# A transformer layer on one core: attention output normalised features first and moved by DMA, x read transposed, four banks shared

**Trace summary.** One profiled execution on the slowest core, in us unless ns is written; L12 is line 12 of the kernel. 1 busy time (PEld: TensorE's weight loads), 2 busy tenths in 40 slices (PEclk: granted clock), 3 DMA queues, 4 the chain that ended last, 5 costly groups with the idle time before them and its releaser, 6 DMA issues.

```text
span 2667.9 us, 51959 instructions
## 1 busy us (share of the span) xinstructions
PE 2490.2 (93%) x17044; PEld 1245.8 (47%) x17044; DVE 2042.1 (77%) x6827; ACT 1889.9 (71%) x4356; POOL 908.5 (34%) x1747
## 2 busy tenths in 40 slices
PE   4379999999999999999999999999999999999894
PEld 3234445445454544444454444445444544444333
DVE  2267788788887878888787888878788888889763
ACT  3156777777777777777777777777777777777673
POOL 1122233233433323343333334333333443324233
PEclk8799999999999999999999999999999999999997
DMA  2563664556556455655645565465556546554401
GB/s 75 102 116 79 112 128 68 132 104 113 107 104 139 71 131 102 117 107 104 136 75 131 98 125 103 101 136 79 131 95 135 96 98 136 80 122 66 94 17 60
DMA packets 266286, 275.26 MB, mean 103 GB/s; under 512 B 87329, under 2 KB 204194, under 8 KB 266018
## 3 DMA queue, kind: packets, MB, share of 16 engines
q1 hardware_dynamic: 266018, 271.93, 52.7%
HBM read 169.61 MB, written 100.66 MB: 101 GB/s over the span
## 4 chain that ended last, share of the span: by engine, by line
PE 71%; ACT 12%; DVE 9%; issue 3%; DMA 2%; SPq 1%; POOL 1%; ACTq 0%; DVEq 0%; POOLq 0%
PE a_pv L874 18%; PE a_s L855 17%; PE a_bank L887 14%; PE a_bank L920 6%; ACT a_probs L981 5%; DVE a_masked L1064 4%; PE a_bank L940 4%; PE a_bank L925 4%; PE a_bank L959 3%; ACT f_x L1018 2%; PE a_bank L903 2%; DVE p_left L1102 2%; PE a_bank L896 1%; ACT f_scaled L1023 1%; DMA p_x<-L_attn_batch 1%
## 5 line engine op out<-in xcount | busy, mean ns | idle before, releaser
L981 ACT ACTIVATE a_probs<-a_s 128x512 f32<-128x512 f32 (+3 forms) x3072 | 1405.7, 493 | 461.9 <-PE a_s L855 435.3
L1064 DVE CUSTOM_DVE_ANT_0 a_masked<-a_bank,w_causal 128x128 f32<-128x128 f32 (+3 forms) x2048 | 905.0, 485 | 160.9 <-PE a_bank L887 151.0
L855 PE MATMUL a_s<-a_q,a_k 99*128 99x512 bf16 (+3 forms) x3072 | 996.1, 330 | 10.3 <-ACT a_probs L981 5.6
L887 PE MATMUL a_bank<-a_k,a_q 96*128 96x512 bf16 (+3 forms) x3072 | 790.5, 327 | 36.8 <-DMA a_q<-scratch_qk 22.1
L1069 DVE TENSOR_REDUCE a_row_part<-a_bank 128x1 f32<-128x512 f32 x1024 | 666.8, 683 | 195.5 <-PE a_bank L887 192.6
L1171 POOL TENSOR_SCALAR_AFFINE_SELECT a_probs<-a_probs 128x512 f32<-128x512 f32 x512 | 327.6, 640 | 1077.1 <-ACT a_probs L981 1076.7
L874 PE MATMUL a_pv<-a_probs,a_v 128*32 128x512 f32 (+3 forms) x6144 | 655.6, 499 | 4.8 <-POOL a_probs L1171 3.5
L855 PEld LDWEIGHTS a_s<-a_q,a_k 99*128 99x128 bf16 x3072 | 290.6, 97 | 629.4 <-ACT a_probs L981 434.9
L887 PEld LDWEIGHTS a_bank<-a_k,a_q 96*128 96x128 bf16 x3072 | 290.9, 98 | 223.7 <-DVE a_row_max L1064 24.0
L920 PE MATMUL a_bank<-p_xt,w_qk 128*128 128x256 f32 x1024 | 272.0, 390 | 19.8 <-DVE p_left L1102 11.7
L1199 POOL TENSOR_TENSOR p_parts<-p_left,p_parts 128x256 bf16<-128x256 f32 x256 | 171.1, 670 | 320.2 <-ACT p_parts L1002 320.2
(11 more groups left out here) (101 smaller groups left out, 1957.8 us busy)
## 6 DMA issues: line engine op xcount, KB each, us to landing
scratch_qk<-p_parts SPq DMA_DIRECT2D x96, 512.0 KB, 4.4
a_k<-scratch_qk SPq DMA_DIRECT2D x384, 128.0 KB, 6.2
a_q<-scratch_qk SPq DMA_DIRECT2D x384, 128.0 KB, 6.8
p_x<-L_attn_batch SPq DMA_DIRECT2D x32, 512.0 KB, 4.0
scratch_v<-p_v SPq DMA_DIRECT2D x32, 512.0 KB, 3.5
a_vin<-scratch_v SPq DMA_DIRECT2D x64, 256.0 KB, 9.6
scratch_out<-a_out_n SPq DMA_DIRECT2D x128, 128.0 KB, 3.0
f_x<-L_attn_batch SPq DMA_DIRECT2D x32, 512.0 KB, 4.2
```

The source lines that it names most:

```text
L855: nc.tensor.matmul(s_ps[(HG * s + h) % S_BANKS][:, 0:cols], k_stack[buf][0:STACK, h, kt * P:(kt + 1) * P], q_stack[buf][0:STACK, h, first: ...
L887: last = nc.tensor.matmul(into[:, i * n:(i + 1) * n], q_stack[buf][0:ROWS, h0 + i, qt * P:(qt + 1) * P], k_stack[buf][0:ROWS, h0 + i, k0:k ...
L981: nc.scalar.activation(probs[s % PROBS][:, h, 0:cols], s_ps[(HG * s + h) % S_BANKS][:, 0:cols], ACT.Exp, scale=SCALE).then_inc(exp_done, 1)
L1064: last = nc.vector.tensor_tensor_reduce(out=masked[job.bank][:, i * cols:(i + 1) * cols], in0=from_bank[:, i * cols:(i + 1) * cols], in1=W ...
```

**Starting point.**

| engine | busy us | share of the span |
|---|---|---|
| TensorE (PE) | 2490.2 | 93% |
| weight loads (PEld) | 1245.8 | 47% |
| VectorE (DVE) | 2042.1 | 77% |
| ScalarE (ACT) | 1889.9 | 71% |
| GpSimd (POOL) | 908.5 | 34% |
| share of 16 DMA engines, hardware queue | | 52.7% |

**Computes.**

```python
def sn_dense(x, W, u, sigma_param):          # W scaled by sigma_param / (v W u2), v and u2 from u
    return x @ (sigma_param[0] / sigma * W)

def attention(batch):
    q, k, v = split(sn_dense(batch, W_qkv, u_qkv, sigma_qkv))      # 16 heads each
    att = einsum('bhqd,bhkd->bhqk', q, k) * 16 ** -0.5
    att = softmax(where(causal == 0, big_neg, att), axis=-1)
    x = einsum('bhqk,bhkd->bhqd', att, v)                          # heads joined: b, n, 256
    return sn_dense(x, W_proj, u_proj, sigma_proj)

def ffn(x):                                   # weight (256, 256)
    x_q = clip(x / input_scale, -448, 448)
    x_dq = x_q.astype(float8_e4m3fn).astype(float32) * input_scale
    return einsum('bsi,oi->bso', x_dq, weight_fp8 * weight_scale) + bias

x = layernorm(x + attention(x))
x = layernorm(x + ffn(x))
```

**Patch.**

- x comes a second time from the host, transposed; two halves `p_xt0` and `p_xt1` are loaded straight into the layout of the projection. The transposes and copies of x go.
- The output stays features first. By transfers, one line of sums per head is spread to 32 partitions (`sum_move`), VectorE inverts it (`inverse`), it is stored to memory (`inv_store`) and read back to the 16 partitions of each head (`inv_load`); GpSimd multiplies (`normalise`), and four transfers put the result into the projection's operand (`o_move`). The transposes of the output, both, its copy, the store to memory and the load from it go. The table NORMALISE says after which step of a group each event stands (-1: of the group before; second number 1: upper half).
- The feed-forward bias is added by GpSimd to x1 in float32 (`f_bias`) and not by a matmul.
- All four banks are used in turn by all jobs. The order of the slots of a batch is changed.

```diff
-X_BANK = (0,)
-M_BANK = (1, 2, 3)
+X_BANK = (0, 1, 2, 3)
+M_BANK = (0, 1, 2, 3)
+NORMALISE = {9: [("sum_move", 0, 1)], 11: [("inverse", 0, 1)], 0: [("inv_store", -1, 1)],
+             1: [("inv_load", -1, 1), ("sum_move", -1, 0)], 2: [("inverse", -1, 0)],
+             3: [("normalise", -1, 1), ("inv_store", -1, 0)], 5: [("o_move", -1, 1), ("inv_load", -1, 0)],
+             7: [("normalise", -1, 0)], 8: [("o_move", -1, 0)]}
@@ attention_jobs
-    out.insert(MAXIMA_LATE + 3, Event("out", 0, 1, 0, 0.9, M_BANK))
-    out.insert(8, Event("out", -1, 0, 0, 0.9, M_BANK))
@@ group_events, at the end of each step s
         out.append(Event("gap", u, 1))
+        out += [Event(kind, u + du, c) for kind, du, c in NORMALISE.get(s, ()) if not (first and du < 0)]
@@ full_script
-    slots = front0 + p0[:10] + front1[:2] + back0 + front1[2:] + p0[10:] + p1[:8] + back1 + p1[8:]
+    slots = front0 + p0 + back0 + front1 + p1 + back1
@@ sync
-                    if e.kind == "out":
-
-                        sp.wait_ge(free[job.bank], job.after)
...
+                    if e.kind == "sum_move":
+
+                        sp.wait_ge(evacuated, 2 * group + 1 - x + 1)
+                        wait_past(sp, inv_ready, 2 * group - x)
+                        for head in range(HG):
+                            sp.dma_start(sums[x][32 * head:32 * head + 32, :],
+                                         out_t[x][32 * head + HD:32 * head + HD + 1, :]).then_inc(sums_moved[x], 16)
+                    if e.kind == "inv_store":
+
+                        sp.wait_ge(inv_ready, 2 * group + 1 - x + 1)
+                        sp.dma_start(S["inv"][group, x].rearrange("(p f) -> p f", p=P), inv_sum[x][:]
+                                     ).then_inc(inv_stored[x], 16)
+                    if e.kind == "inv_load":
+
+                        sp.wait_ge(inv_stored[x], 16 * (group + 1))
+                        if group:
+                            sp.wait_ge(normalised, 2 * group - x)
+                        else:
+                            sp.wait_ge(inv_cleared, 2)
+                        for head in range(HG):
+                            sp.dma_start(inv_wide[x][32 * head:32 * head + HD, :],
+                                         S["inv"][group, x, head * HALF:(head + 1) * HALF].partition_broadcast(HD)
+                                         ).then_inc(inv_loaded[x], 16)
+                    if e.kind == "o_move":
+
+                        sp.wait_ge(normalised, 2 * group + 1 - x + 1)
...
+                        for head in range(HG):
+                            row = g % 2 * GD + head * HD
+                            sp.dma_start(f_o_t[to_batch % 2][row:row + HD, g // 2, x * HALF:(x + 1) * HALF],
+                                         out_t[x][32 * head:32 * head + HD, :]).then_inc(o_moved[x], 16)
@@ tensor
-                    if e.kind == "out":
...
-                    if e.kind == "p_xt":
...
-                    if e.kind == "f_ot":
...
+                    if e.kind == "f_pj":
+                        b, at = it + u, (1 - h) * HALF + x * P
                         if x == 0:
+                            pe.wait_ge(o_moved[1 - h], head_moves * NG * (b + 1))
                         for c in range(KC):
-                            last = nc.tensor.matmul(into[:, 0:D], f_o_t[:, c, x * P:(x + 1) * P], W["proj"][:, c, :],
+                            last = nc.tensor.matmul(into[:, 0:D], f_o_t[b % 2][:, c, at:at + P], W["proj"][:, c, :],
                                                     start=c == 0, stop=c == KC - 1)
@@ f_ff
-                        nc.tensor.matmul(into[:, 0:D], W["ones_b"][:], W["bias3"][:], start=True, stop=False)
@@ scalar, evacuate
                         act.wait_ge(values_done, NS * group + LAST[x] + 1)
-                        if not start_of_all:
-
-                            act.wait_ge(inv_ready, 2 * group + 1 - x)
+                        wait_past(act, o_moved[x], head_moves * group)
                         nc.scalar.activation(out_t[x][:], pv_ps[:], ACT.Copy).then_inc(evacuated, 1)
@@ vector
-                    if e.kind == "out":
...
+                    if e.kind == "inverse":
+                        dve.wait_ge(sums_moved[x], head_moves * (group + 1))
+                        wait_past(dve, inv_stored[x], 16 * group)
+                        nc.vector.reciprocal(inv_sum[x][:], sums[x][:]).then_inc(inv_ready, 1)
@@ gpsimd
+                    if e.kind == "normalise":
+                        pool.wait_ge(inv_loaded[x], head_moves * (group + 1))
+                        nc.gpsimd.tensor_tensor(out_t[x][:], out_t[x][:], inv_wide[x][:], ALU.mult
+                                                ).then_inc(normalised, 1)
+                    if e.kind == "f_bias":
+
+                        pool.wait_ge(scaled_ready, 2 * n + x + 1)
+                        nc.gpsimd.tensor_tensor(x1[h][:, piece, :], x1[h][:, piece, :],
+                                                W["bias"][:].unsqueeze(1).to_broadcast([P, 2, D]), ALU.add
+                                                ).then_inc(x1_biased, 1)
```

More of the change, by code:

```diff
@@ L16 @@
 from contextlib import ExitStack
-from dataclasses import dataclass
+from dataclasses import dataclass, replace
 FP32 = mybir.dt.float32
@@ L125, in _ @@
                     sp.dma_start(scal[:, i:i + 1], A[name].partition_broadcast(P)).then_inc(loaded, 16)
[L126 to L132, removed]
+                sp.dma_start(W["bias"][:], A["bias"].partition_broadcast(P)).then_inc(loaded, 16)
             @block.gpsimd
@@ L356, in lay_jobs @@
         while todo and jobs_spent * steps_cost <= steps_spent * jobs_cost:
[L357 to L363, removed]
+            e = todo.pop(0)
             jobs_spent += e.cost
@@ L419, in project_items @@
     slots = []
[L420 to L424, removed]
     for i in range(NG * 2):
-        pe = Event("p_qk", ahead, i, h, 0.95, fills, needs=xt_last)
+        pe = Event("p_qk", ahead, i, h, 0.95, fills)
         slots.append([pe, Event("p_hi", ahead, i, h, needs=pe), Event("p_left", ahead, i, h, needs=pe),
                       Event("p_mid", ahead, i, h, needs=pe), Event("p_lo", ahead, i, h)])
-    slots[-1].append(Event("p_store_qk", ahead, 0, h))
     for t in range(HT):
@@ L432, in project_items @@
         slots.append([pe, Event("p_v_copy", ahead, t, h, needs=pe)])
+    slots[-3].append(Event("p_store_qk", ahead, 0, h))
     slots[-1].append(Event("p_store_v", ahead, 0, h, needs=pe))
+    slots[-1].append(Event("p_load", ahead + 1, 0, h, needs=pe))
     return slots
@@ L443, in finish_items @@
     front, back = [], []
[L444 to L448, removed]
     adds = []
     for t in range(HT):
-        pe = Event("f_pj", ahead, t, h, 0.95, fills, needs=ot_last)
+        pe = Event("f_pj", ahead, t, h, 0.95, fills)
         front.append([pe, ev("f_add1", t, pe)])
@@ L458, in finish_items @@
         [ev("f_stats1", HT - 1, adds[-1])],
[L459 to L460 removed]
+        [ev("f_aggr1")],
+        [ev("f_norm1")],
         [ev("f_x1", 0), ev("f_x1", 1)],
@@ L463, in finish_items @@
         [ev("f_scale", 0), ev("f_scale", 1)],
[L464 to L468, removed]
+        [ev("f_clip", 0), ev("f_clip", 1), ev("f_and", 0), ev("f_and", 1)],
+        [ev("f_magic", 0), ev("f_magic", 1)],
+        [ev("f_push", 0), ev("f_push", 1)],
+        [ev("f_pull", 0), ev("f_pull", 1)],
+        [ev("f_bias", 0), ev("f_bias", 1)],
     ]
@@ L490, in beside, with full_script @@
 def beside(slots, *chains):
[L492 to L495, removed]
+    for chain, at in chains:
+        for i, events in enumerate(chain):
+            slots[min(at + i, len(slots) - 1)] += events
     return slots
-def full_script(p_ahead, f_ahead, fills):
+def full_script(p_ahead, f_ahead, fills, carried):
     p0, p1 = (project_items(p_ahead, h, fills) for h in range(2))
@@ L504, in full_script, with one_batch_back, finish_script @@
     front1, middle1, back1, after1 = finish_items(f_ahead, 1, fills)
-    slots = front0 + p0[:10] + front1[:2] + back0 + front1[2:] + p0[10:] + p1[:8] + back1 + p1[8:]
[L506 to L512, removed]
+    slots = front0 + p0 + back0 + front1 + p1 + back1
+    mid0_at, after0_at = len(front0), len(front0 + p0 + back0)
+    mid1_at = after0_at + len(front1)
+    beside(slots, (carried, 0), (middle0, mid0_at), (after0, after0_at), (middle1, mid1_at))
+    slots[-3].append(Event("f_load", f_ahead + 1, 0, 0, needs=front1[-1][0]))
+    return slots, after1
+def one_batch_back(chain):
+    return [[replace(e, u=e.u - 1) for e in events] for events in chain]
 def project_script(ahead, fills):
     slots = project_items(ahead, 0, fills) + project_items(ahead, 1, fills)
-    slots[0].insert(0, Event("p_load", ahead, 0, 0))
     return slots
-def finish_script(ahead, fills):
+def finish_script(ahead, fills, carried=()):
     front0, middle0, back0, after0 = finish_items(ahead, 0, fills)
```

(69 more changed lines are left out.)

92 lines of the change are left out of this document (27 added, 65 removed).

**After the run.** The kernel now needs 22.6% more time.

The kernel with the change took 3280.46 us (median of 4 runs, 3277.39 to 3283.2) against 2675.92 us before (median of 4 runs). The ratio is 1.226, with a 95% interval from 1.224 to 1.229: 605 us slower. The forecast was slower too, but 2980 us and at most 3120.

The account below looks back on a forecast made before the run. TensorE was taken to set the pace in the middle (98.7% busy). 2677 - 210 saved + 540 of TensorE standing = 3007 us, less some absorbed by banks: 2980 us, between 2760 and 3120.

Parts of the forecast that it names:

- the chain's timing: Per group, VectorE waits some 12 us for sums behind queued loads; TensorE stands about 9 us, 540 us in all.
- the saving of 210 us: In the middle of the kernel, taking transposes and bias matmuls off TensorE saves at most 245 us, counted as 210.

**Why the forecast had the right mechanism and too short a time.**

**The main cause.** The change puts a chain of dependent transfers in the queue that also issues every load, in order. In each of the 64 groups the queue waits for the stored inverses, which land behind about 1.75 MB of loads (twelve of 128 KB and one of 256 KB), 15 us into the group; only then does it issue the other half's sums, for which VectorE has been waiting. VectorE stood 627.9 us in all for its reciprocals, and TensorE stood 450 us for banks that VectorE had to read (240.1 and 209.8), where in the kernel before all its waits for VectorE came to 37 us. With the store, load, move and reciprocal of the chain put at other steps, and all else left as the change has it, the kernel took 2701.79 us instead of 3280.46: the places and the order of the transfers and of those who wait for them are worth 579 of the 605 us lost.

**Held: the chain's timing.** The forecast said that the inverses are stored about 15 us into the group, the sums land at about 23, VectorE waits 12 us, the banks let TensorE run on for 2 to 3 us, and TensorE then stands 9 us. In the group whose loads begin at 1295.67 us it was 15.3, 20.8 (the reciprocal starts at 1316.45), 9.53, 2.7 and 7.74 us. TensorE's idle time rose by 556 us; 540 had been forecast. That this sum met so well is in part luck: some 500 us of the rise are waits for VectorE, and 66 are the wait for the shift (a small transfer, made from the row maxima, that the next group's first scores read), which the forecast did not have. With the sums moved ahead of the queue's own wait alone the kernel took 2984.68 us, 296 less, and VectorE then still waited about 4.8 us a time for sums that stood behind the loads. So both parts of the delay are shown, the wait inside the queue and the loads ahead in it. The Trainium skill, DMA: Bandwidth & Descriptors, section "Queues, rings and completion order", says that each DMA engine consumes descriptors in ring order and that the write to the semaphore lands only after every earlier write of that engine; the 9.2 us landing of an 8 KB store behind the loads agrees, against a smallest of 1.4 us.

**Failed: the saving of 210 us, the first term of the sum.** The forecast took off 210 us for the transposes and the bias matmuls, and put nothing for the low clock after each wait. But TensorE's busy time did not fall at all, it rose by 57 us. With both terms as measured, 556 us more idle and 57 more busy, the sum is the difference of the two profiled spans, 613 us. The term was wrong in two ways:

- It was too large from the start. It was read from the busy times of four groups of rows (195.8 us) and idle time before them (48.8 us, of which 42.4 are three waits for x to load; 10.7 of that kind are left). Yet the matmuls overlap, and the busy times of all groups of the kernel before add to 3365 us where TensorE as a whole is busy 2490. In the timeline of the kernel before (start and length in us) a bias matmul of 0.27 us moves the next start by 0.11, and four transposes of 0.60 by 0.44:

```profile
1324.26 0.60 PE L932 MATMUL a_bank<-w_ident,f_o 128*128 128x128 f32 x4
1324.70 0.38 PE L855 MATMUL a_s<-a_q,a_k 99*128 99x512 bf16 x1
...
1331.52 0.27 PE L956 MATMUL a_bank<-w_bias,w_ones_b 128*128 128x256 bf16 x1
1331.63 0.82 PE L959 MATMUL a_bank<-w_ffn,f_xqt 128*128 128x256 bf16 x6
```

  By such steps, 0.43 to 0.59 us for each of 256 sets of four transposes and 0.11 for each of 128 bias matmuls, the work taken off is worth about 135 us; this is an estimate from a few places of the trace.
- The clock was left out. TensorE's standing lets the granted clock fall to 1.2 GHz, and the work after the wait runs slow: 634 ns for scores that take 382 ns at 2.4 GHz. Over the run the mean clock is 0.887 against 0.977. The groups that stay have the same counts of matmuls, and their busy times together rose by 190 us, or 6% (3169.6 to 3359.6). Between the change and the same work with its waits moved away (clock 0.952), TensorE's busy time differs by 118 us (2547.5 and 2429.4) on top of 463 us of idle time (734 and 271); together they are the difference of the spans, 581 us. How much of the 118 is the clock alone was not separated. The Trainium skill, TensorE: Matmul & The Clock Gate, section "HAM oscillation — how this bites in real kernels", describes this pattern, a kernel whose TensorE waits for transfers again and again and starts cold each time; the trace agrees, with 0.50 from 1316 to 1320 us.

No gain in time ever showed. With nearly all waits of the change moved away the kernel was still 1% slower than before. TensorE was 61 us less busy there (2429.4 against 2490.2), not 135, and the groups that stay had still grown by 2.5% (3169.6 to 3249.1) at the lower clock; and it was 94 us more idle. That idle time is accounted for: its waits for ScalarE, which stood itself until the output was moved away, and for the shift rose from 6.8 to 130.6 us (100.4 and 30.2). Both come for the most part from the queue: with a second pair of output tiles the first fell to 13.7 us, the second rose to 121.4, and the time stayed (2713.27 us). How much would be won without them is open: no run here is free of waits. Weight loads of the scores waited for ScalarE 434.9 us before and 466.7 after the change, so that some of the busy time taken off may have been no time; no run tests this.

**Not seen in the forecast: the issue time of small transfers, and GpSimd.** In the groups read one transfer mostly occupies the queue for 0.35 to 0.8 us, and its size does not show in that (0.36 us for a store of 512 KB, 0.7 for a shift of 3 KB); single ones take up to 1.9. Before, 25 transfers were issued in one group (1348.26 to 1388.12 us) and filled 13 of its 40 us; after, 49 in one group (1342.39 to 1392.45 us) fill 29 of its 50. So what is put ahead of the shift in the queue delays it. TensorE waited for it 1.2 us in all before, 67.3 with the change, 263.8 with only the consumers moved, 121.4 with the chain at other steps and a second pair of output tiles. And where VectorE did not wait (the reciprocal of a constant at its old place), the kernel still took 2878.65 us, with GpSimd standing 721.7 us for the inverses and TensorE 153 us behind GpSimd (108.8 and 44.2). In the change itself TensorE waits under 5 us for these two (1.1 and 3.5), probably because VectorE's wait already covers GpSimd's.

**Not the cause.** The shared banks, the new order of slots and the bias on GpSimd are all in the kernel that took 2701.79 us. So they can't be the cause of the 579 us. No run takes them out one by one, so a part of the missing gain could be theirs. The trace leaves little room for it: the two waits named above rose by more (124 us) than TensorE's idle time did (94).

**What stays open:** the size of the saving without queue waits, and the exact share of the low clock in the loss.

**What to carry to other kernels.**

Before a step through the vector engine is replaced by a chain of transfers, write down for one period what the issuing queue does in order: every issue with its length, every wait inside the queue, and the bytes of bulk loads ahead of each small transfer; the consumer's place comes from that sum, not from the transfer's best landing time. A small transfer's median landing says nothing where some of them always stand behind the loads: look at the largest, and at those of the one place in the period. When a wait is removed and the time stays, look whether the next wait has the same queue at its root; and add to each standstill of TensorE the work that then runs at the low clock. Price matmuls that are to go by how far they move the next start, not by the busy time of their group: the groups overlap.

**What was not expected of the hardware.**

- An 8 KB store landed after 1.4 us at the least and 13.8 us at the most. Where 1.75 MB of loads had just been issued on the same queue it took 9.2 and 8.3 us, and 14 us after the last of them 1.4.
- The issue time counts: a transfer of 3 KB (the shift, 640 ns at the median in the kernel before) keeps the queue longer than one of 128 KB (426 ns).
- The granted clock was 0.80 in the last whole 4 us of a standstill of 7.74 us, 0.50 in the 4 us in which work began again and 0.84 in the 4 after that, so that a wait costs more than its length.
